# A fused two-layer decoder on one core: another way into the second cross-attention

**Profiler page.** The page is one execution under the profiler, slowest core; times in us unless marked ns, Lnnn a source line. Parts: engine busy times, 40 slices in busy tenths (PEclk is TensorE's granted clock), DMA queues, the critical chain, the costliest instruction groups (busy, mean ns, idle before and its releaser), DMA issues.

```text
span 922.4 us, 10241 instructions
## 1 busy us (share of the span) xinstructions
PE 792.5 (86%) x3568; PEld 569.5 (62%) x3568; DVE 617.5 (67%) x891; ACT 537.7 (58%) x1004; POOL 246.4 (27%) x150
## 2 busy tenths in 40 slices
PE   5566999999999998747777778999999999999952
PEld 2344666566565655434666654788888888888731
DVE  2845889899899963473676756757777677561137
ACT  1333666666665550223677734978979879677311
POOL 4241000000000010000000010667667677678400
PEclk9666999999999999756899868999999999999965
DMA  5515546445435113310000000001001010000000
GB/s 131 132 45 123 114 104 139 107 93 136 112 78 120 41 32 110 130 28 23 1 0 1 1 25 2 27 2 46 21 27 46 2 47 21 2 21 22 1 0 10
DMA packets 48201, 48.95 MB, mean 53 GB/s; under 512 B 32110, under 2 KB 41782, under 8 KB 48149
## 3 DMA queue, kind: packets, MB, share of 16 engines
q1 hardware_dynamic: 42885, 45.71, 20.1%
q10 hardware_dynamic: 5265, 2.60, 1.1%
HBM read 28.67 MB, written 0.50 MB: 32 GB/s over the span
## 4 chain that ended last, share of the span: by engine, by line
PE 68%; DVE 16%; ACT 9%; DMA 3%; issue 2%; POOL 1%; ACTq 0%; POOLq 0%; DVEq 0%
PE ps L900 12%; PE ps L747 12%; PE ps L837 5%; PE ps L711 4%; PE ps L884 4%; PE ps L885 4%; PE ps L886 4%; PE ps L639 4%; PE ps L733 3%; PE ps L922 3%; DMA scratch<-SH 3%; PE ps L1098 2%; DVE MX L1700 2%; PE ps L1106 2%; PE ps L811 1%
## 5 line engine op out<-in xcount | busy, mean ns | idle before, releaser
L629 POOL TENSOR_TENSOR PL<-P,PH 125x896 fp32r<-125x896 f32 x96 | 208.9, 2176 | 117.0 <-ACT PH L1382 116.8
L747 PE MATMUL ps<-prob_room,CX 125*97 125x448 f32 (+1 forms) x384 | 175.8, 540 | 0.0
L1256 ACT ACTIVATE prob_room<-ps,col_top 125x448 f32<-125x448 f32 x192 | 119.7, 632 | 47.8 <-PE ps L733 47.5
L1742 DVE SCALAR_TENSOR_TENSOR prob_room<-prob_room 125x448 f32<-125x448 f32 x192 | 112.2, 618 | 22.5 <-ACT prob_room L1256 16.0
L1673 DVE TENSOR_REDUCE MXC<-ps 128x2 f32<-128x1000 f32 (+1 forms) x77 | 88.3, 1147 | 53.1 <-PE ps L837 53.1
L1379 ACT ACTIVATE P<-ps,col_top 125x896 f32<-125x896 f32 x96 | 96.9, 1009 | 42.0 <-PE ps L886 41.3
L1700 DVE TENSOR_REDUCE MX<-ps 112x1 f32<-112x1500 f32 x64 | 109.3, 1712 | 15.7 <-PE ps L711 14.8
L733 PE MATMUL ps<-QS,KS 98*125 98x224 f32 x384 | 116.8, 387 | 1.2 <-DMA QS<-scratch 1.2
L733 PEld LDWEIGHTS ps<-QS,KS 98*125 98x125 f32 x384 | 71.1, 191 | 58.1 <-issue 47.5
L1382 ACT ACTIVATE PH<-ps,col_top 125x896 fp32r<-125x896 f32 x96 | 96.0, 1000 | 0.0
L711 PE MATMUL ps<-KS,QS 96*112 96x500 f32 x192 | 71.5, 483 | 6.0 <-DVE MX L1700 6.0
(11 more groups left out here) (372 smaller groups left out, 1452.5 us busy)
## 6 DMA issues: line engine op xcount, KB each, us to landing
KS<-KH SPq DMA_DIRECT2D x64, 187.5 KB, 3.8
RB<-scratch SPq DMA_DIRECT2D x14, 448.0 KB, 4.0
KS<-KL SPq DMA_DIRECT2D x32, 187.5 KB, 3.9
raw<-in_ctx_dram SPq DMA_DIRECT2D x8, 562.5 KB
CX<-in_ctx_dram SPq DMA_DIRECT2D x7, 562.5 KB
prob_room<-scratch SPq DMA_DIRECT2D x16, 224.0 KB, 3.1
wide_room<-in_L_attn_Whg_dram SPq DMA_DIRECT2D x4, 768.0 KB, 7.6
prob_room<-in_L_attn_Wo_dram SPq DMA_DIRECT2D x4, 384.0 KB, 8.2
```

The source lines that it names most:

```text
L629: pool.tensor_tensor(PL[g % 3][:, :, :], P1[g % 2][:, :, :], PH[g % 3][:, :, :].bitcast(F32), ALU.subtract).then_inc(on("p_split"), 1)
L747: mm(bank(6 + half, n)[0:CA, :], CX0[b % 4][:, kt, :], P[:, i % PB, 0:n], start=(kt == 0), stop=(kt == KT - 1)).then_inc(on("p_used"), 1)
L1256: fn(P[:, i % PB, 0:HALF], bank(3 + i % SB, HALF)[0:KP, :], ACT.Exp, bias=col_top[0:KP, 0:1]).then_inc(on("p_made"), 1)
L1742: stt(P[:, i % PB, 0:HALF], P[:, i % PB, 0:HALF], TOP_EXP, LB[half][0:KP, :], ALU.min, ALU.max).then_inc(on("p_clipped"), 1)
```

**Timings so far.**

| | us |
|---|---|
| median of 3 runs | 921.91 (920.73 to 922.26) |
| the profiled execution's own time | 924.08 |
| its span in the profile | 922.4 |
| PE busy | 792.5 (86%) |
| DVE busy | 617.5 (67%) |
| ACT busy | 537.7 (58%) |
| POOL busy | 246.4 (27%) |
| mean granted TensorE clock | 0.905 |

**Task.**

```python
def _L1_attn_ref(x, Wp, bp, g1, Whg, bhg, Wo, bo, g2, gf, Wf, bf):   # the recurrence, L = 4
    h = x @ Wp + bp
    for i in range(L):
        hg = rmsnorm(h, g1[i], HID) @ Whg[i] + bhg[i]
        hid, gate = (hg[..., :DI], hg[..., DI:])
        ...
        h = scan @ Wo[i] + bo[i] + h
        h = rmsnorm(h, g2[i], HID) + h
    return rmsnorm(h, gf, HID) @ Wf + bf

def _L1_xattn_ref(x, context, g_x, b_x, g_c, b_c, Wq, Wk, Wv, Wo):
    xn = layer_norm(x, g_x, b_x)
    cn = layer_norm(context, g_c, b_c)
    q = (xn @ Wq).reshape(B, N, H, DH).transpose(0, 2, 1, 3)
    k = (cn @ Wk).reshape(B, M, H, DH).transpose(0, 2, 1, 3)
    v = (cn @ Wv).reshape(B, M, H, DH).transpose(0, 2, 1, 3)
    attn = jax.nn.softmax(jnp.einsum('bhid,bhjd->bhij', q, k) * scale, axis=-1)
    out = jnp.einsum('bhij,bhjd->bhid', attn, v)
    return out.transpose(0, 2, 1, 3).reshape(B, N, INNER) @ Wo
```

**Patch.**

- Queries of batch 0: ScalarE copies each half from PSUM straight into the rounded QH, half by half; VectorE then copies the same half to QT. Before, PSUM was copied to QT (one half on each engine) and QH was cast from QT in one piece. The sweep's first three steps ask only for the first half.
- Queries of batch 1 are made for all heads by themselves (16 matmuls of 56 columns), between the first steps of the sweep; the rest is 16 matmuls of 336 columns in place of 392. Heads 13 to 15 of the rest move into the main loop, behind the scores of its first two tiles.
- Context 1 is turned (first 1000 keys) and split before the queries of batch 0 are made, and no longer just ahead of the main loop.
- Sums of squares in the recurrence: contexts 0 and 1 took 6 tiles in each of the four layers; now 3 ahead of the layers, 9 in layer 0, 6 in layers 1 and 2 each, none in layer 3. Both inverse roots and both scalings now lie within the recurrence.
- The remainder QL of the queries leaves out row 96, and on VectorE the shift comes before the remainder of batch 0.
- The maxima go SBUF to SBUF into row 96 of QH and QL, two DMAs and no DRAM. In the first cross-attention rows 96 and 97 of QS are likewise written from SH directly, and only the lower bound goes through DRAM. The denominators go from UB to DN8 directly.

```diff
--- before.py
+++ after.py
@@ -114,6 +114,7 @@
...
+REST = (13, 15, H)
 FLIP, TURN01, TURN2, LATE_FINAL = 9, 9, 4, 8
@@ -357,7 +358,6 @@
...
         SH1 = plain("SH1", [NR, 3, 128], "RS")
         MXC = plain("MXC", [128, 3 * NR + 1], "LG", 1152)
-        rows1 = nc.dram_tensor("rows1", (2, 2, HQ), F32, kind="Internal").ap()
         bias1 = nc.dram_tensor("bias1", (B, HQ), F32, kind="Internal").ap()
@@ -412,12 +412,13 @@
...
                 own = slice(HALF * h, HALF * h + HALF)
                 sp.wait_ge(on("lb_made"), u + 1)
-                sp.dma_start(scratch[k, 0:3, own].rearrange("t (g n) -> g t n", n=GW), SH[h][:, :, :]).then_inc(on("sh_stored"), 16)
+                sp.dma_start(scratch[k, 2, own].rearrange("(g n) -> g n", n=GW), SH[h][:, 2, :]).then_inc(on("sh_stored"), 16)
+                if u:
+                    sp.wait_ge(on("qs_loaded"), 32 * u)
+                    sp.wait_ge(on("lb_loaded"), 16 * u)
+                for t in range(2):
+                    sp.dma_start(QS[n % 3][96 + t:97 + t, 2 * h:2 * h + 2].rearrange("p j h q -> p (j h q)").bitcast(F32), SH[h][:, t, :]).then_inc(on("qs_loaded"), 16)
                 sp.wait_ge(on("sh_stored"), 16 * (u + 1))
-                if u:
-                    sp.wait_ge(on("qs_loaded"), 16 * u)
-                    sp.wait_ge(on("lb_loaded"), 16 * u)
-                sp.dma_start(QS[n % 3][96:98, 2 * h:2 * h + 2].rearrange("p j h q -> p (j h q)").bitcast(F32), scratch[k, 0:2, own]).then_inc(on("qs_loaded"), 16)
                 if n:
@@ -444,9 +445,7 @@
...
                 if b >= 1:
                     sp.wait_ge(on("u_copied"), 2 * b)
-                    sp.dma_start(scratch[k, 3:4, :], UBS[k][CC:CA, :]).then_inc(on("den_out"), 16)
-                    sp.wait_ge(on("den_out"), 16 * b)
-                    sp.dma_start(DN8[:, :], scratch[k, 3, :].rearrange("(g n) -> g n", n=NR)).then_inc(on("den_in"), 16)
+                    sp.dma_start(DN8[:, :], UBS[k][CC:CA, :]).then_inc(on("den_in"), 16)
                 if b + 3 < B:
@@ -490,10 +489,8 @@
...
                 k = b % 3
                 sp.wait_ge(on("sh1_ready"), b + 1)
-                sp.dma_start(rows1[b % 2].rearrange("t (r c) -> r t c", r=NR), SH1[:, 0:2, :]).then_inc(on("row_stored"), 16)
-                sp.wait_ge(on("row_stored"), 16 * (b + 3) if b else 32)
-                sp.dma_start(QH[k][CC:CA, :].bitcast(F32), rows1[b % 2, 0:1]).then_inc(on("row_loaded"), 16)
-                sp.dma_start(QL[k][CC:CA, :].bitcast(F32), rows1[b % 2, 1:2]).then_inc(on("row_loaded"), 16)
+                for t, row in enumerate((QH[k], QL[k])):
+                    sp.dma_start(row[CC:CA, :].bitcast(F32), SH1[:, t, :]).then_inc(on("row_loaded"), 16)
@@ -502,20 +499,17 @@
...
             raw_context(2)
-            sp.wait_ge(on("qt_copied0"), 1)
-            sp.wait_ge(on("qt_copied1"), 1)
+            sp.wait_ge(on("qt_copied0"), 2)
             bias_rows(0, 1, 1)
             shift_row(0)
-            sp.wait_ge(on("qt_copied1"), 1 + H)
-            bias_rows(1, B, 3)
+            sp.wait_ge(on("qt_copied1"), 2 + H)
+            bias_rows(1, B, 2)
             for b in range(B):
...
                     e = B - 1 + b
                     sp.wait_ge(on("u_copied"), 2 * (B + b))
-                    sp.dma_start(scratch[k, 3:4, :], UB[CC:CA, :]).then_inc(on("den_out"), 16)
-                    sp.wait_ge(on("den_out"), 16 * e)
-                    sp.dma_start(DN8[:, :], scratch[k, 3, :].rearrange("(g n) -> g n", n=NR)).then_inc(on("den_in"), 16)
+                    sp.dma_start(DN8[:, :], UB[CC:CA, :]).then_inc(on("den_in"), 16)
                     sp.wait_ge(on("den0_inverse"), e)
@@ -722,7 +716,7 @@
...
                 g, half, kt = b * HALVES + i, i // KT, i % KT
                 if kt == 0:
-                    pe.wait_ge(on("qs_loaded"), 16 * (2 * b + half + 1))
+                    pe.wait_ge(on("qs_loaded"), 32 * (2 * b + half + 1))
                 if i == 0 and b < 2:
@@ -805,10 +799,17 @@
...
                         last.then_inc(on("qt_made"), 1)
+            def heads_second(half, src):
+
+                pe.wait_ge(on("qt_copied0"), half + 1)
+                for h in range(8 * half, 8 * half + 8):
+                    last = mm(bank(6 + half, Q, Q * (h % 8))[0:CA, :], KG[:, h, :], src[:, Q:2 * Q], start=True, stop=True)
+                last.then_inc(on("qt_made"), 1)
+
             def heads_rest(h, src):
-                pe.wait_ge(on("qt_copied%d" % (h % 2 if h < 2 else 1)), 1 if h < 2 else h)
-                mm(bank(6 + h % 2, N - Q)[0:CA, :], KG[:, h, :], src[:, Q:N], start=True, stop=True).then_inc(on("qt_made"), 1)
+                pe.wait_ge(on("qt_copied1"), h + 1)
+                mm(bank(6 + h % 2, N - 2 * Q)[0:CA, :], KG[:, h, :], src[:, 2 * Q:N], start=True, stop=True).then_inc(on("qt_made"), 1)
@@ -839,7 +840,9 @@
...
                 pe.wait_ge(on("ct_high"), 2)
-                pe.wait_ge(on("q_cast"), 1)
+                pe.wait_ge(on("q_cast"), 1 if r < 3 else 2)
+                if r == 0:
+                    pe.wait_ge(on("ct_split"), 3)
                 if r >= 2:
@@ -852,7 +855,7 @@
...
                 pe.wait_ge(on("max_ready"), maxima(n, s))
                 if s == 0:
-                    pe.wait_ge(on("q_cast"), n + 1)
+                    pe.wait_ge(on("q_cast"), n + 2)
                     pe.wait_ge(on("ct_split"), 2 * n + 1)
@@ -892,6 +895,7 @@
...
                 if kt == 0:
                     pe.wait_ge(on("c_split"), b + 1)
+                    pe.wait_ge(on("qt_copied1"), 2 + H)
                 for half in range(2):
@@ -959,15 +963,16 @@
...
             def attend1(src):
                 pe.wait_ge(on("k_ones"), 3)
-                ahead = [0, 2, 3, 5, 6, 8, 9]
+                ahead = [0, 0, 1, 3, 4, 6, 8]
                 for r in range(NR):
                     first_rows(r)
+                    if r < 2:
+                        heads_second(r, src)
                     for h in range(ahead[r - 1] if r else 0, ahead[r]):
                         heads_rest(h, src)
                 flip_max(0)
-                for h in range(ahead[-1], H):
+                for h in range(ahead[-1], REST[0]):
                     heads_rest(h, src)
-                turn01(1)
                 pe.wait_ge(on("k_ones"), 4)
@@ -975,6 +980,9 @@
...
                         if kt in early and b + 1 < B:
                             row_step(b + 1, early[kt][1])
+                        if b == 0 and kt < 2:
+                            for h in range(REST[kt], REST[kt + 1]):
+                                heads_rest(h, src)
                         if kt == FLIP and b + 1 < B:
@@ -1143,6 +1151,7 @@
...
             turn(0, 1, 6)
             norm(4, X[:, :])
+            turn(1, 0, 2)
             pe.wait_ge(on("yx_ready"), 1)
@@ -1311,13 +1320,19 @@
...
             def heads_first():
-                act.wait_ge(on("qt_made"), 2)
-                fn(QT[:, 0, HALF:HQ], bank(7, HALF)[0:CA, :], ACT.Copy).then_inc(on("qt_copied1"), 1)
-
-            def heads_rest():
-                for h in range(H):
-                    act.wait_ge(on("qt_made"), h + 3)
-                    fn(QT[:, 1:B, Q * h:Q * h + Q], bank(6 + h % 2, N - Q)[0:CA, :].rearrange("p (b q) -> p b q", b=B - 1), ACT.Copy).then_inc(on("qt_copied1"), 1)
+                for half in range(2):
+                    act.wait_ge(on("qt_made"), half + 1)
+                    fn(QH[0][:, HALF * half:HALF * half + HALF], bank(6 + half, HALF)[0:CA, :], ACT.Copy).then_inc(on("q_cast"), 1)
+
+            def heads_second():
+                for half in range(2):
+                    act.wait_ge(on("qt_made"), half + 3)
+                    fn(QT[:, 1, HALF * half:HALF * half + HALF], bank(6 + half, HALF)[0:CA, :], ACT.Copy).then_inc(on("qt_copied1"), 1)
+
+            def heads_rest(heads):
+                for h in heads:
+                    act.wait_ge(on("qt_made"), h + 5)
+                    fn(QT[:, 2:B, Q * h:Q * h + Q], bank(6 + h % 2, N - 2 * Q)[0:CA, :].rearrange("p (b q) -> p b q", b=B - 2), ACT.Copy).then_inc(on("qt_copied1"), 1)
@@ -1333,8 +1348,7 @@
...
                     act.wait_ge(on("rows_made"), maxima(n, 0))
                 else:
-                    act.wait_ge(on("qt_copied0"), 1)
-                    act.wait_ge(on("qt_copied1"), 1)
+                    act.wait_ge(on("qt_copied0"), 2)
                 fn(q_size[:, :], QT[:, n, :], ACT.Abs).then_inc(on("q_size"), 1)
@@ -1342,8 +1356,7 @@
...
                     act.wait_ge(on("s_made"), B * HALVES + KT * (n - 2))
                 else:
-                    act.wait_ge(on("qt_copied0"), 1)
-                    act.wait_ge(on("qt_copied1"), 1 + H if n else 1)
+                    act.wait_ge(on("qt_copied1"), 2 + H if n > 1 else 2)
                 fn(QH[n % 3][:, :], QT[:, n, :], ACT.Copy).then_inc(on("q_cast"), 1)
@@ -1392,16 +1405,17 @@
...
             def attend1():
-                q_cast(0)
+                heads_second()
```

(53 more changed lines are left out.)

**After the run.** New time over old: 0.9941, so faster.

The changed kernel takes 916.61 us (median of 5 runs, 913.84 to 918.62) against 922.06 us (920.73 to 922.37): 5.45 us less, a ratio of 0.9941 with a 95% interval of 0.9920 to 0.9962. The profiled execution took 918.62 us, the slowest of the five, with a span of 916.9 us against 922.4.

The account below looks back on a forecast made before the run. TensorE, always busy in the second cross-attention's main loop, was taken as the bound there, so the gain had to come ahead of it. Recurrence -0.8, way in -4.5 and first cross-attention -0.5 make -5.8: 916.1 us, range 912.5 to 919.3.

Parts of the forecast that it names:

- The recurrence: Four recurrent layers: layer 3 loses 2.2 us, layer 0 gets 1.1 more, one more root about 0.3; together about -0.8 us.
- The step that missed: Fourth recurrent layer: six ScalarE squares between table load and squares of the state, 2.2 us on the chain of waits.
- The way in: Up to the second cross-attention's main loop: first exponential 5 to 6 us earlier, less 1 to 1.5 given back; net -4.5.
- The three heads in the main loop: Start of the second cross-attention's main loop: three heads moved in, about 0.6 us each, give back 1 to 1.5 us.
- The first cross-attention: Its store through DRAM stands on the chain, but denominators aren't waited for: -0.5 us at most.
- The other part of the step: First cross-attention: TensorE waited only 1.2 us for the store through DRAM, so the gain is 0.5 us at most.

**Why the prediction was right in its sum, and wrong in some of its terms.**

The forecast was 916.1 us, the kernel took 916.61. The main cause of the gain is shown: waits at two places went away. The way in, from the first query matmul of the second cross-attention to its first exponential, shrank from 32.6 to 28.7 us (3.9), and the first cross-attention by 2.6 us (195.3 to 192.6). The same code gave the same way in whenever it was profiled (32.61 and 32.64 us before; 28.70, 28.71 and 28.72 us after), and the changed first attention took 192.64 to 192.67 us in four traces. With the old row moves of the first cross-attention put back it took 196.3 us and the kernel 2.4 us more; with the queries of batch 0 rounded from their copy again the way in took 31.5 us and the kernel 1.8 us more (both by the ratios to the kernel before, with intervals that overlap that of the change). The two places make 6.5 us; the measured 5.45 has an uncertainty of 1.9, and it also holds what TensorE's clock does in between.

**The recurrence, forecast at 0.8 us less.** Too large. The step that missed took six squares in the fourth layer, 2.2 us, for time on the chain of waits. The layer did lose them, but ScalarE then waited 1.32 us for the state that VectorE was still adding up, and from its table load to the squares of the state it took 2.60 us in place of 3.45. From the last layer's first table load to the final projection it was 22.5 us in most traces of the changed code (22.0 in the first) against 23.0. Layer 0 took 0.2 us more at like clocks (30.2 against 30.06), layer 1 took 0.3 less and layer 2 took 0.4 more. Together that is 0.2 us of gain, far below what the clock does there: the whole recurrence took 124.0 us at a mean granted clock of 0.88 and 120.9 us at 0.92 in two traces of the old code, and 123.2 to 123.9 us in the changed one. The wait that lay hidden under the removed work should have been looked up: what would the engine wait for next?

**The way in, forecast at 4.5 us less.** It was 3.9. The forecast was 5 to 6 us up to the first exponential, less 1 to 1.5 us that three heads would cost in the main loop. It took the gain to lie behind the flip (the small matmul that turns the maxima of the sweep), because the sweep would end about where it did. Behind the flip it was right: 5.8 us to the first exponential in place of 11.2. Ahead of it it was not. Rounding the queries from PSUM by halves started the sweep 2.7 us sooner behind the first query matmul (3.25 us in place of 5.92; 3.8 in two more traces of the changed way in), but the sweep then ran 19.6 us to the flip in place of 15.5. So the flip came 1.4 us later behind the first query matmul, 22.9 us in place of 21.5. On the clock of the whole kernel it came at the same time (565.66 us against 565.89), because the queries themselves were made 1.65 us earlier.

What lengthened the sweep is the 32 small matmuls for the queries of batch 1 together with a low clock: at a granted clock of 0.50 they took 5.5 us. With two useless matmuls ahead of the queries, which kept the clock at 1.00, they took 3.0 us, and the sweep ran 14.2 us to the flip. Put back alone, the old way of rounding cost 2.7 us in the trace, the largest piece tried. Without the split of batch 1 the three pieces (to the sweep, to the flip, to the first exponential) were 3.7, 15.1 and 10.2 us, 28.9 in all against 28.7; but its clock was low for only 5 us of the sweep and not 12.6, so what the split is worth at a like clock is not known. About 1 us is left behind the flip (10.2 against 11.2); the early turning of context 1, the direct move of the maxima and the new order on VectorE share it, and none was tried alone.

**The three heads in the main loop, forecast to give back 1 to 1.5 us.** They gave back nothing that can be seen: from the first exponential to the end both kernels take 345.4 us, and with the heads ahead of the loop again it was 345.5. At the loop's start TensorE had waited 1.29 us for the maxima of batch 1 before, and waited 0.72 us with the heads in it. That this term was too dear by about as much as the sweep was too cheap is luck.

**The first cross-attention, forecast at 0.5 us at most.** It gained 2.6. Here the mechanism was missed: the prediction said that the denominators (the sums by which the outputs are divided) are not waited for, and put them at nothing. No compute engine waits for them, but SyncE does, and it issues in order. SyncE's issues in the kernel before, and then in the changed one:

```profile
129.11 0.23 SPq L447 DMA_DIRECT2D scratch<-UBroom  x1
130.31 0.35 SPq L449 DMA_DIRECT2D DN<-scratch  x1
130.70 0.32 SPq L455 DMA_DIRECT2D CX<-in_ctx_dram  x1
131.17 4.83 SPq L415 DMA_DIRECT2D scratch<-SH  x1
138.99 0.23 SPq L420 DMA_DIRECT2D QS<-scratch  x1
```

```profile
128.95 0.49 SPq L454 DMA_DIRECT2D CX<-in_ctx_dram  x1
130.42 3.91 SPq L415 DMA_DIRECT2D scratch<-SH  x1
134.43 1.34 SPq L420 DMA_DIRECT2D QS<-SH  x2
```

With the round trip of the denominators gone, the load of a whole context is issued 1.5 us ahead of the store of the shift rows and not 0.5 us, and the issue of that store takes 3.91 us in place of 4.83. The changed kernel also stores one row there and not three, but that is not what shortens the issue. The same store with one row and the old way of the denominators, and with three rows and the denominators direct:

```profile
130.40 4.95 SPq L415 DMA_DIRECT2D scratch<-SH  x1
```

```profile
130.55 4.04 SPq L415 DMA_DIRECT2D scratch<-SH  x1
```

The Trainium skill, "DMA: Bandwidth & Descriptors", section "Two DMAs through the same engine are not ordered", says that within one queue of one DMA engine descriptors start in order. The rows are in keeping with it: before, 7.8 us passed from the start of this store to the issue that waits for its data (131.17 to 138.99), and 1.8 us (116.27 to 118.05) where no context load stood just ahead. That the context load is what slows the store was read from these rows and not tried by itself.

What was tried is each of the two moves by itself: the QS rows (rows 96 and 97 of QS, which hold the shift of the scores) and the denominators. From 195.3 us (196.3 in the second kernel with the old paths), QS rows direct alone gave 194.0, denominators direct alone 193.1, and both 192.65. The two overlap, for they shorten the same queue, and the denominators are the larger. VectorE's wait for the lower bound (the third row of the same store), which SyncE brings right behind the QS rows, went the same way: 5.4 us before, 4.9 with QS rows direct, 2.8 with denominators direct, 0.6 with both.

The other part of the step, that TensorE waited only 1.2 us for the QS rows, was a fair size for those rows: moved directly and alone they gained 1.3 us, known to about 1 us by the two traces with the old paths. The weight loads of the same matmuls show more. At one such place in the kernel before:

```profile
140.35 0.29 PEld L733 LDWEIGHTS ps<-QS,KS 98*125 98x125 f32 x2 [1.03 <-DMA QS<-scratch]
140.35 0.48 PE L733 MATMUL ps<-QS,KS 98*125 98x224 f32 x2 [0.22 <-DMA QS<-scratch]
```

The weight load stood for 1.03 us, while the matmuls ahead of it ran for most of that time and the matmul row shows 0.22 of it. Over the stage the weight loads waited 4.5 us, and that is too much as a price: it fell by 3.5 us with the QS rows direct, for the 1.3 us gained.

**What was not in the sum: the clock.** TensorE's granted clock fell to 0.50 about 2.2 us behind the end of the 1.69 us in which it waited for the normed tokens, and stayed there for 13.7 us, 12.6 of them in the sweep. In the kernel before it was at 0.50 for 10.2 us at the same place. At that level, the lower of its two (1.2 and 2.4 GHz), three matmuls of the sweep took 1.60 us and not 0.92, a set of 16 small ones 2.75 us and not 1.50, and VectorE waited 2.12 and 2.19 us between maxima. Two matmuls of no use put into that wait kept the clock at 1.00; the way in fell from 28.7 to 22.8 us and the kernel to 911.60 us, about 5 us less. That is nearly as much as the whole change had gained. Elsewhere the clock only scatters: the stage of the quantised layer, the same code in all, took 56.21 us in the trace of the changed kernel, 51.03 in one and 54.2 to 54.7 in the rest, and by that chance the profile of the change shows 2.0 us lost in code that it does not touch. There the 16 matmuls that turn the second cross-attention's weights took 3.57 us at a granted clock of 0.50 in the changed kernel, and 1.93 us at 1.00 in the kernel before. The Trainium skill, "TensorE: Matmul & The Clock Gate", section "What's actually happening", says that the number of slow matmuls varies from run to run of the same kernel with the phase of the clock's monitor; these stages agree.

So the errors were a term that was 2.1 us too small (first cross-attention) and two that were 0.6 us too large each (recurrence and way in): with the stages as measured the sum would have been 6.7 us and not 5.8, and the median's 5.45 agrees with either inside its uncertainty. That the forecast came within 0.5 us of the median is in part luck: errors of both signs, and an unsteady clock, stand behind it.

**What to carry to other kernels.**

A store and reload through DRAM can cost most where other transfers queue behind its wait, also when no compute engine needs its result soon: read the issuing engine's queue as well as the waits of the compute engines. Here TensorE's matmuls waited 1.2 us for one such move, and it was worth 1.3; the move that no compute engine waited for was worth more, 2.2 us with the other left as it was. The wait of the weight loads, 4.5 us, was no price for either. When work is taken off an engine, ask what it will wait for next: 2.2 us of squares left 0.9 us. Before sizing a latency-bound stretch, read the granted clock along it; if it falls right behind a short wait of TensorE, filling that wait may be worth more than shortening the work.

**What was not expected of the hardware.**

- Two matmuls of 448 columns that compute nothing, in a 1.69 us wait, took 5.0 us off the median (911.60 against 916.61), by holding the granted clock at 1.00 in place of 0.50 on the way in. A wait of 1.69 us was followed by 13.7 us at 0.50, in which TensorE was busy all the time.
- How long the low clock lasted there went with the code more than with chance: 10.2 us in both traces of the old way in, 13.7 us in three of the changed one, 17 us with the old rounding put back.
- The store of the shift rows from four partitions held SyncE's issue for 4.8 to 4.9 us in the kernel before where a context load had been issued 0.5 us before, for 3.8 to 3.9 us in the changed kernel where it had been issued 1.5 us before, and for 0.27 us with no context load just ahead.
- Rows moved SBUF to SBUF took SyncE 1.3 us to issue for two DMAs, against 0.23 us for the one load from DRAM, and still TensorE's matmuls no longer waited for them (0 us against 1.2), for the wait on the store was gone.
